# The single-head layer of a four-layer graph transformer: unrolled over batches, with three x buffers and an earlier projection

**Profile.** One profiled execution on the slowest core, in us unless ns is written; L12 is line 12 of the kernel. 1 busy time (PEld: TensorE's weight loads), 2 busy tenths in 40 slices (PEclk: granted clock), 3 DMA queues, 4 the chain that ended last, 5 costly groups with the idle time before them and its releaser, 6 DMA issues. The chain is left out here.

```text
span 6404.8 us, 80592 instructions
## 1 busy us (share of the span) xinstructions
PE 5403.8 (84%) x26368; PEld 2814.3 (44%) x26368; DVE 3870.9 (60%) x5682; ACT 2533.7 (40%) x3028; POOL 2577.7 (40%) x1277
## 2 busy tenths in 40 slices
PE   6888888888888977888898988587778888888886
PEld 3444444535344443444444444476634444444442
DVE  6756465564656426666666675365566676667664
ACT  2434334252434423444444444354334433443443
POOL 2424233242424323555555455200124554455446
PEclk7999999998989987999999999788879989998998
DMA  3212122121212012322323222232222222322230
GB/s 98 57 40 70 37 58 57 40 61 49 64 36 70 27 37 64 87 68 64 87 65 91 57 77 60 80 112 85 87 69 80 59 70 64 89 59 69 64 83 28
DMA packets 269700, 419.67 MB, mean 66 GB/s; under 512 B 63235, under 2 KB 161923, under 8 KB 269315
## 3 DMA queue, kind: packets, MB, share of 16 engines
q1 hardware_dynamic: 269314, 414.47, 23.4%
HBM read 225.59 MB, written 35.13 MB: 41 GB/s over the span
## 5 line engine op out<-in xcount | busy, mean ns | idle before, releaser
L1257 POOL TENSOR_TENSOR L_probs<-L_probs,L_edge_t 128x1024 f32<-128x1024 f32 x768 | 1833.8, 2389 | 2459.7 <-ACT L_probs L839 2459.6
L1011 DVE TENSOR_REDUCE L_max_part<-L_small 128x1 f32<-128x512 f32 x2880 | 1859.4, 684 | 1351.1 <-PE L_small L564 1333.4
L564 PE MATMUL L_small<-L_k_stack,L_q_stack 96*128 96x512 f32 (+1 forms) x2880 | 1228.4, 492 | 244.5 <-DVE L_max_part L1011 210.3
L839 ACT ACTIVATE L_probs<-L_big 128x1024 f32<-128x1024 f32 x768 | 785.8, 1023 | 1151.4 <-PE L_big L595 1149.9
L1056 DVE TENSOR_TENSOR L_probs<-L_big,L_edge_t 128x1024 f32<-128x1024 f32 x768 | 937.5, 1221 | 357.7 <-ACT L_big L839 347.7
L595 PE MATMUL L_big<-L_q_stack,L_k_stack 98*128 98x512 f32 (+1 forms) x3072 | 1039.8, 456 | 125.0 <-DVE L_probs L1056 48.5
L564 PEld LDWEIGHTS L_small<-L_k_stack,L_q_stack 96*128 96x128 f32 (+1 forms) x2880 | 549.5, 202 | 1000.5 <-DVE L_max_part L1011 707.8
L609 PE MATMUL L_pv<-L_probs,L_v 128*32 128x512 f32 x6144 | 873.1, 642 | 0.3
L615 PE MATMUL L_rowsum<-L_probs,ones 128*32 128x512 f32 x6144 | 830.2, 613 | 0.0
L839 ACT ACTIVATE L_big<-L_big 128x1024 f32<-128x1024 f32 x768 | 785.7, 1023 | 18.0 <-PE L_big L595 17.3
L595 PEld LDWEIGHTS L_big<-L_q_stack,L_k_stack 98*128 98x128 f32 (+1 forms) x3072 | 586.2, 210 | 402.3 <-DVE L_probs L1056 119.0
(11 more groups left out here) (119 smaller groups left out, 4781.5 us busy)
## 6 DMA issues: line engine op xcount, KB each, us to landing
L_adj<-in_adj SPq DMA_DIRECT2D x384, 256.0 KB, 2.9
L_q_stack<-L_split_hi SPq DMA_DIRECT2D x384, 128.0 KB, 2.6
L_k_stack<-L_split_hi SPq DMA_DIRECT2D x384, 128.0 KB, 2.4
L_adj<-in_adj SPq DMA_DIRECT2D x64, 512.0 KB, 3.7
L_q_stack<-L_split_lo SPq DMA_DIRECT2D x192, 128.0 KB, 2.6
L_k_stack<-L_split_lo SPq DMA_DIRECT2D x192, 128.0 KB, 2.4
L_recip_bc<-recips_by_row SPq DMA_DIRECT2D x96, 256.0 KB
x_after_L<-L_y SPq DMA_DIRECT2D x40, 512.0 KB, 3.0
```

The lines of the kernel that those rows point to most:

```text
L564: pe.matmul(tile[:, :], qs[g][0:k_max, h, c * P:(c + 1) * P], ks[g][0:k_max, h, mh * HALF:(mh + 1) * HALF], start=True, stop=True).then_in ...
L839: act.activation(out, tile[:, :], ACT.Exp).then_inc(exp_done, 1)
L1011: dve.tensor_reduce(max_part[:, h * NC + c, mh:mh + 1], tile[:, :], AX.X, ALU.max).then_inc(max_taken, 1)
L1257: pool.tensor_tensor(pr, pr, et[:, mc, None, nh * HALF:(nh + 1) * HALF].to_broadcast([P, 2, HALF]), ALU.mult).then_inc(probs_ready[0], 1)
```

**Starting point.**

| what | value |
| --- | --- |
| profiled execution, its own time | 6406.59 us |
| span of its trace | 6404.8 us |
| L2 in the trace: first load of x to last `finish` | 4055.4 to 4594.4 us |
| from 4068 to 4597 us: TensorE busy, VectorE busy, granted clock | 404.25 us, 322.06 us, 0.86 |
| granted clock from 4199 to 4204, 4204 to 4210, 4210 to 4216 us | 1.00, 0.58, 0.57 |
| the three logit passes of a chunk (L1686, L1690, L1693), mean | 1277, 1225, 1220 ns |
| the exponential (L1625), mean | 1147 ns |
| one of the eight products of `numbers` (L1674), mean | 480 ns |
| `finish` (L1703), mean | 484 ns |

**Reference program.**

```python
feat_proj = jnp.einsum('bnd,de->bne', feats, W_fc) + b_fc
q = jnp.einsum('bnd,do->bno', feat_proj, w_q) + b_q
k = jnp.einsum('bnd,do->bno', feat_proj, w_k) + b_k
logits = q + jnp.swapaxes(k, 2, 1)
masked = logits + (1.0 - adj_mat) * NEG_BIG
masked = jnp.where(masked >= 0, masked, LEAKY_SLOPE * masked)
atten = jax.nn.softmax(masked, axis=-1)
out = jnp.einsum('bnm,bmd->bnd', atten, feat_proj)
return out + feats
```

**Change tried.** The loop is gone: all eight batches are written out in Python. x has three buffers instead of two, and a batch is loaded two batches ahead at chunk 3 (one ahead at chunk 1 before). The projection of the next batch starts two chunks earlier: x is turned at chunks 0 and 1, projected at 2 and 3. The numbers k and q are taken at chunks 5 and 6, and k is spread at 6. Logits and probabilities have three buffers instead of two, and the waits for them are looser by one chunk.

```diff
-    X_STEPS, F_STEPS, K_STEP, Q_STEP, K_ROW_STEP = (2, 3), (4, 5), 6, 7, 7
-    A_SLOTS = 4
+    X_STEPS, F_STEPS, K_STEP, Q_STEP, K_ROW_STEP = (0, 1), (2, 3), 5, 6, 6
+    A_SLOTS, X_SLOTS, Z_SLOTS = 4, 3, 3
...
-        def run(eng, graph):
-            graph(0, 0, True, False)
-            graph(1, 1, False, False)
-            with eng.Fori(2, BATCH - 2, 2) as b:
-                graph(b, 0, False, False)
-                graph(b + 1, 1, False, False)
-            graph(BATCH - 2, 0, False, False)
-            graph(BATCH - 1, 1, False, True)
+        def run(graph):
+            for b in range(BATCH):
+                graph(b, b % 2, b == 0, b == BATCH - 1)
+
+        def slot(b, c):
+            return (b * NC + c) % Z_SLOTS
...
-            def load_x(b, par):
-                sp.dma_start(x_rows[par][:, :, :], x_in[bass.ds(b, 1), :, :].rearrange("o (c p) d -> p (o c) d", p=P)
-                             ).then_inc(x_loaded[par], DMA)
+            def load_x(b):
+                if b >= X_SLOTS:
+                    sp.wait_ge(y_ready, (b - X_SLOTS + 1) * NC)
+                sp.dma_start(x_rows[b % X_SLOTS][:, :, :], x_in[bass.ds(b, 1), :, :].rearrange("o (c p) d -> p (o c) d", p=P)
+                             ).then_inc(x_loaded[b % X_SLOTS], DMA)
...
             for c in range(A_SLOTS - 1):
                 load_adj(0, c, True)
+            load_x(1)
...
-                    if c == 1 and not last:
-                        if not first:
-
-                            wait_from(sp, y_ready, (b + 1) * NC - NC)
-                        load_x(b + 1, 1 - par)
+                    if c == 3 and b + 2 < BATCH:
+                        load_x(b + 2)
...
             def exp(b, c):
-                wait_from(act, p_turned, n - 1)
+                wait_from(act, p_turned, n - Z_SLOTS + 1)
-                act.activation(prob[c % 2][:, :], logit[c % 2][:, :], ACT.Exp, bias=neg_max[:, c % 4:c % 4 + 1],
+                act.activation(prob[slot(b, c)][:, :], logit[slot(b, c)][:, :], ACT.Exp, bias=neg_max[:, c % 4:c % 4 + 1],
...
             def logits(b, par, c):
-                z = logit[c % 2]
+                z = logit[slot(b, c)]
-                wait_from(dve, exp_done, n - 1)
+                wait_from(dve, exp_done, n - Z_SLOTS + 1)
```

More of the change, by code:

```diff
@@ L1399, in sem @@
             return sems[-1]
-        x_rows = [sb(f"x_rows{i}", [P, NC, D]) for i in range(2)]
+        x_rows = [sb(f"x_rows{i}", [P, NC, D]) for i in range(X_SLOTS)]
         feat = [sb(f"feat{i}", [P, NC, D]) for i in range(2)]
@@ L1407, in single_head_layer @@
         adj_sb = [sb(f"adj{i}", [P, N]) for i in range(A_SLOTS)]
-        logit = [sb(f"logit{i}", [P, N]) for i in range(2)]
-        prob = [sb(f"prob{i}", [P, N]) for i in range(2)]
+        logit = [sb(f"logit{i}", [P, N]) for i in range(Z_SLOTS)]
+        prob = [sb(f"prob{i}", [P, N]) for i in range(Z_SLOTS)]
         prob_t = [sb(f"prob_t{i}", [P, NC, P]) for i in range(2)]
@@ L1422, in single_head_layer @@
         weights_loaded, minus_big_ready = sem("weights_loaded"), sem("minus_big_ready")
-        x_loaded = [sem(f"x_loaded{i}") for i in range(2)]
+        x_loaded = [sem(f"x_loaded{i}") for i in range(X_SLOTS)]
         adj_loaded = [sem(f"adj_loaded{i}") for i in range(A_SLOTS)]
@@ L1454, in load_adj @@
                              ).then_inc(adj_loaded[c % A_SLOTS], DMA)
-            def load_x(b, par):
-                sp.dma_start(x_rows[par][:, :, :], x_in[bass.ds(b, 1), :, :].rearrange("o (c p) d -> p (o c) d", p=P)
-                             ).then_inc(x_loaded[par], DMA)
-            load_x(0, 0)
+            def load_x(b):
[3 more added lines that the diff above has]
+                             ).then_inc(x_loaded[b % X_SLOTS], DMA)
+            load_x(0)
             for dst, src in ((wfc[:, :, :], w["W_fc"].rearrange("(k p) o -> p k o", p=P)),
@@ L1493, in store @@
                              y[hf][:, :, :]).then_inc(stored[hf], DMA)
-            run(sp, graph)
+            run(graph)
             for hf in range(2):
@@ L1510, in small_slot, with turn_x @@
                 return small[(n_small - 1) % 2]
-            def turn_x(b, par, hf):
-                pe.wait_ge(x_loaded[par], (b - par) * (DMA // 2) + DMA)
+            def turn_x(b, hf):
+                pe.wait_ge(x_loaded[b % X_SLOTS], (b // X_SLOTS + 1) * DMA)
                 for k in range(KC):
@@ L1516, in turn_x @@
                     for c in range(HC):
-                        mm = pe.transpose(tile[:, c * P:(c + 1) * P], x_rows[par][:, hf * HC + c, k * P:(k + 1) * P], ident[:, :])
+                        mm = pe.transpose(tile[:, c * P:(c + 1) * P], x_rows[b % X_SLOTS][:, hf * HC + c, k * P:(k + 1) * P], ident[:, :])
                     mm.then_inc(x_turned, 1)
@@ L1546, in turn_p @@
                 for m in range(NC):
-                    mm = pe.transpose(turned[c % 2][:, m * P:(m + 1) * P], prob[c % 2][:, m * P:(m + 1) * P], ident[:, :])
+                    mm = pe.transpose(turned[c % 2][:, m * P:(m + 1) * P], prob[slot(b, c)][:, m * P:(m + 1) * P], ident[:, :])
                 mm.then_inc(p_turned, 1)
@@ L1560, in _ @@
             for hf in range(2):
-                turn_x(0, 0, hf)
+                turn_x(0, hf)
             for hf in range(2):
@@ L1575, in graph @@
                         if c in X_STEPS:
-                            turn_x(b + 1, 1 - par, c - X_STEPS[0])
+                            turn_x(b + 1, c - X_STEPS[0])
                         if c in F_STEPS:
@@ L1582, in graph @@
                     attend(b, par, NC - 1)
-            run(pe, graph)
+            run(graph)
         @block.scalar
@@ L1662, in graph @@
                             exp(b + 1, 0)
-            run(act, graph)
+            run(graph)
         @block.vector
@@ L1703, in finish @@
                 dve.scalar_tensor_tensor(out=y[c // HC][:, c % HC, :], in0=out_ps[c % 2][:, 0:D], scalar=inv[:, c % 4:c % 4 + 1],
-                                         in1=x_rows[par][:, c, :], op0=ALU.mult, op1=ALU.add).then_inc(y_ready, 1)
+                                         in1=x_rows[b % X_SLOTS][:, c, :], op0=ALU.mult, op1=ALU.add).then_inc(y_ready, 1)
             dve.memset(minus_big[:, :], NEG_BIG).then_inc(minus_big_ready, 1)
@@ L1722, in graph @@
                     finish(b, par, NC - 1)
-            run(dve, graph)
+            run(graph)
         @block.gpsimd
@@ L1739, in graph @@
                     bias_f(b + 1, 1 - par)
-            run(pool, graph)
+            run(graph)
 def clear(nc, sems):
```

**Outcome.** Change in run time: -1.1%.

The changed kernel takes 6325.18 us (median of four runs, 6323.78 to 6326.98) against 6398.28 us for the kernel before in the same comparison: ratio 0.9885, 95% interval 0.9873 to 0.9897, 73.1 us less. The profiled execution took 6326.47 us with a span of 6324.6 us. The forecast was 6343 us, range 6326 to 6366.

What follows compares the result with a forecast made beforehand. TensorE's idle time in L2 was taken as the loss: 14.7 us per batch less about 6.5 that stays gives 8, taken as 7.6; seven seams make 53 us, hence 6343 us, range 6326 to 6366.

Steps and rivals of the forecast that it cites:

- Where the time was lost before: End of each L2 batch: TensorE idle 14.7 us of 64.84, almost all in two holes behind VectorE waits of 5.97 and 7.24.
- What stays: VectorE's list after a finish, 8.7 us against TensorE's 4.66: holes of about 4 us at chunk 6, 1 to 3 at the seam.
- The slow matmuls behind the second hole: Only those behind the first hole were priced, 2.65 us; half-clock time may shrink or stay, so 7.6 us per batch taken.
- The third x buffer: Loads of x in L2: loading earlier is worth about nothing, as x was hardly waited for.
- The third logit buffer: Logits in L2: brings nothing, since finish stands between the logits in VectorE's list.
- The missing loop: Batches written out in L2: worth about nothing.
- The way to the other side: Numbers before logits at neighbouring chunks only move 14.7 us of holes; slow clock costs about 3 us per batch; 6417 us; slower: 0.03.
- the 4 us taken off: Half-clock time in L2 may shrink or stay, so 7.6 us per batch was taken.
- the sum of 53 us: Total gain in L2: 7.6 us per batch over seven seams.

**Why the prediction had the direction right and the gain too small.**

The main cause of the 73 us: the jobs for the next batch stand two chunks earlier (the numbers k and q, which are eight products each on VectorE, and the row of k, one chunk earlier), so that VectorE's logits no longer queue behind a wait for the projected features and for the row of k, and TensorE no longer stands still for them. Its waits for the exponentials in the layer fell from 112.6 to 52.8 us, 59.8 us less. With only the old places put back in the changed kernel the time is 6400.7 us against 6398.4 us before: the places bring the whole gain, though 50 us of it only together with the third x buffer.

- **Where the time was lost before: right.** The forecast read two holes (stretches in which TensorE stands idle) at the end of each batch, one from VectorE's wait for the biased features, in front of the numbers k, and one at the seam, the passage to the next batch, from its wait for the row of k. Both of VectorE's waits fell: 5.97 us to nothing, 7.24 us to 1.7 to 1.9 us.
- **What stays: right.** The forecast reckoned 8.7 us from a finish through numbers k, logits and exponential, against 4.66 us of turn (TensorE transposes a chunk's exponentials) and attention, thus a hole of about 4 us, and one of 1 to 3 us at the seam. Measured: 4.54 and 1.47 us. The waits of TensorE in the layer went down by 59.8 us, where 8.2 us for each of seven seams, 57 us, were reckoned.
- **The slow matmuls behind the second hole: the step that failed.** The forecast priced the slow matmuls behind the first hole only, 2.65 us, and left those behind the hole at the seam out of its sum; of half-clock time it said that it "may shrink or stay", and it took 7.6 instead of 8.2 us per batch. Behind the first hole that time stayed: the hole fell from 7.15 to 4.55 us, but the turn and attention behind it took 50.9 us over the seven batches, before as after. Behind the hole at the seam it vanished: that hole fell from about 6 to 1.5 us, the turn behind it from 1.97 to 1.09 us and the attention from 4.70 to 3.62, over the seven batches from 46.6 to 33.0 us, 13.6 us less. Of this comes nearly all of the 15.0 us by which the layer's 2040 matmuls became shorter (404.25 to 389.24 us, granted clock 0.86 and then 0.92).
- **The third x buffer: wrong in its reason.** The forecast held the earlier loads to be worth about nothing, as x was hardly waited for. That was true at the old places only. With two x buffers and the new places TensorE waited six times for x, 42.4 us together, and the kernel took 6374.8 us: 50 us of the gain hang on this buffer. It did not hurt the sum, since the change has both. Whether two buffers would do with x turned a chunk later was not tried. The Trainium skill (Perfetto Trace Analysis, Optimization Strategy) says that the same gap repeating on the engine that should be full can mean too few buffers; the trace agrees, with about 7 us at each of six seams of the run with two x buffers.
- **The third logit buffer: right.** With two the kernel took 6321.1 us, ratio to the kernel before 0.9872 (0.9856 to 0.9889) against 0.9885 (0.9873 to 0.9897) with three. **The missing loop: right** as far as shown, at the old places (6400.7 us); at the new ones it was not tried.
- **The way to the other side:** the forecast feared that numbers at two neighbouring chunks only move the holes and stretch the slow clock over three chunks, to 6417 us. It did not come. The numbers do stand before the logits at two neighbouring chunks, but only one of them shows a long hole, of 4.54 us.

The two halves of the move were split: with early projection and the old places of numbers and row of k the kernel took 6359.5 us, so 39 us come from the projection and 34 us from the rest. The first part was larger than reckoned before that run, which expected 6375 to 6385 us.

The missing term could have been read from the trace before: behind the hole at the seam the turn took 1.97 us against 1.04 and the attention 4.70 against 3.62, 2.0 us together, and two chunks later, behind a hole of 1.44 us, the turn took 1.09 us. Seven seams make 14 us. With these, and without the 4 us taken off (seven times 0.6), the sum of 53 us would have been about 71 us, and 73.1 were measured.

**What to carry to other kernels.**

When engines run their lists in order, a job for the next batch belongs where its inputs are long done and where the engine that waits behind it has other work; read the wait in front of the job and the work of the waiting engine, and the hole that will be left can be reckoned, here once to about half a microsecond (about 4 against 4.54 us) and once 1.3 us too long (4.3 against 3.02 us, with the numbers put back). Count the matmuls that run slow behind each hole, not only the first, as part of the hole's price: here they were a fifth of the gain (15.0 of 74.8 us). That part need not shrink with the hole: from 7.15 to 4.55 us nothing of it came back here, from about 6 to 1.5 us nearly all. A buffer that looks idle before a change can be what the change stands on: ask for each earlier job when its input can start to arrive.

**What the runs showed of the hardware.**

- A hole of about 3.0 us (3.00 to 3.03) was followed by a slow turn in three of seven batches (1.97 us) and by a turn at nearly full speed in the other four (1.09 us), in the same run with the numbers put back. Behind matmuls at full speed, holes of 0.8 to 1.7 us were followed by turns of 1.09 or 1.10 us in this layer, in all runs.
- Holes of 4.5 us and more were followed by turns of 1.96 or 1.97 us in the kernel before and in the changed one. Not always elsewhere: in the run with two x buffers three holes of 4.54 and 4.55 us were followed by turns of 1.32, 1.36 and 1.49 us, with slow attentions of about 5 us behind them.
- A hole that shrank from 7.15 to 4.55 us cost as much in slow matmuls behind it as before (50.9 us over seven batches both times).
- Seven times 100 additional matmuls made the kernel before 24.6 us faster: work that nothing reads paid for itself, since the turns behind the two holes then took 1.09 us instead of 1.97.
